# A residual stream kept token-major and added on VectorE, with every engine's list laid anew

## The diff under test

A second copy of the residual, `stream`, lies token-major in SBUF. It is loaded from a token-major copy of the input, and each closing adds the projection to it on VectorE and normalises it in place. The identity products go. The second attention's output bias is added to the stream by GpSimd in the network's tail, so its products go too, and so does the memset of the row of ones. ScalarE's copy of the sum out of PSUM goes. All lists of `ORDERS` are laid anew, those of the last stage too.

```diff
     def close_tensor(self, pe, layer):
...
             for t in range(2):
-                ts, y = slice(P * t, P * t + P), self.misc[:, D * t:D * t + D]
-                nc.tensor.matmul(y, self.o_sb[:, ts], w["wo"][:, :], start=True, stop=False)
-                if not rotary:
-                    nc.tensor.matmul(y, self.ones_row[:, :], self.wo_bias[:, :], start=False, stop=False)
-                mm = nc.tensor.matmul(y, self.xT[:, first + P * t:first + P * t + P],
-                                      self.consts["ident"][:, :], start=False, stop=True)
+                mm = nc.tensor.matmul(self.misc[:, D * t:D * t + D], self.o_sb[:, P * t:P * t + P], w["wo"][:, :],
+                                      start=True, stop=True)
             mm.then_inc(self.y_done, 1)
...
     def close_vector(self, dve, layer):
         for m in self.batches(layer):
+            y = self.stream[m % BATCH]
+            dve.wait_ge(self.y_done, m + 1)
+            dve.wait_ge(*self.stream_ready(m))
+            self.nc.vector.tensor_tensor(y, self.misc[:, 0:2 * D].rearrange("p (t d) -> p t d", t=2), y,
+                                         ALU.add).then_inc(self.y_taken, 1)
+            yield
             dve.wait_ge(self.y_taken, m + 1)
-            self.ln.find_stats(self.nc, dve, self.y_sb, m + 1)
+            self.ln.find_stats(self.nc, dve, y, m + 1)
             yield
-            at_least(dve, self.zt_done, m)
-            self.ln.apply(self.nc, dve, self.y_sb, m + 1)
+            self.ln.apply(self.nc, dve, y, m + 1, y)
...
     def close_scalar(self, act, layer):
...
-            act.wait_ge(self.y_done, m + 1)
-            at_least(act, self.ln.z_ready, 2 * m)
-            nc.scalar.copy(self.y_sb[:, :, :], self.misc[:, 0:2 * D].rearrange("p (t d) -> p t d", t=2)).then_inc(self.y_taken, 1)
-            yield
...
 class GeluNetwork:
...
-    TAIL = "y 0, y 1, stats 0, rstd 0, apply 0, turn 0, take 0, stats 1, rstd 1, apply 1, turn 1, take 1"
+    TAIL = "y 0, y 1, sum 0, stats 0, rstd 0, apply 0, turn 0, take 0, bias 0, sum 1, stats 1, rstd 1, apply 1, turn 1, take 1, bias 1"
...
-                    mm = nc.tensor.matmul(self.psy[h][:, t, :], self.of_half(h)[:, P * t:P * t + P],
-                                          self.consts["ident"][:, :], start=False, stop=True)
...
+            if kind == "sum":
+                nc.vector.tensor_tensor(y, self.psy[h], y, ALU.add).then_inc(self.summed, 1)
...
+            elif kind == "bias":
+                nc.gpsimd.tensor_tensor(self.stream[h], self.stream[h], bias, ALU.add).then_inc(self.biased, 1)
...
+                sp.dma_start(stream_all[:, :, :, :], d["x_tokens"].rearrange("(b t p) d -> p b t d", b=BATCH, p=P)).then_inc(stream_in, 16)
```

More of the change, by code:

```diff
@@ L93, with __init__ @@
 class Normaliser:
-    def __init__(self, sb, sems, consts, tiles, prefix=""):
+    def __init__(self, sb, sems, consts, tiles, prefix="", own_z=True):
         self.tiles, self.consts = tiles, consts
@@ L99, in __init__ @@
         self.var_eps, self.rstd = sb(prefix + "var_eps", [P, tiles]), sb(prefix + "rstd", [P, tiles])
-        self.z = sb(prefix + "z", [P, tiles, D])
+        self.z = sb(prefix + "z", [P, tiles, D]) if own_z else None
         self.bn_done, self.mv_done, self.eps_added, self.rstd_done, self.z_ready = sems(
@@ L124, in find_rstd, with apply @@
                                 ALU.pow).then_inc(self.rstd_done, 1)
-    def apply(self, nc, dve, y, n):
+    def apply(self, nc, dve, y, n, z=None):
         dve.wait_ge(self.rstd_done, n)
@@ L129, in apply @@
         for t in range(self.tiles):
-            nc.vector.tensor_scalar(self.z[:, t, :], y[:, t, :], self.mean_var[:, t, 0:1], self.rstd[:, t:t + 1],
+            nc.vector.tensor_scalar((self.z if z is None else z)[:, t, :], y[:, t, :], self.mean_var[:, t, 0:1], self.rstd[:, t:t + 1],
                                     ALU.subtract, ALU.mult).then_inc(self.z_ready, 1)
@@ L158, with __init__ @@
 class Attention:
-    def __init__(self, nc, early, sb, sems, psum, consts, xT, weights, x_ready):
+    def __init__(self, nc, early, sb, sems, psum, consts, xT, stream, weights, x_ready, stream_ready):
         self.nc, self.consts, self.xT, self.weights, self.x_ready = nc, consts, xT, weights, x_ready
+        self.stream, self.stream_ready = stream, stream_ready
         self.qk_terms = early("qk_terms", [P, 2, 2, SEQ])
@@ L170, in __init__ @@
         self.v_bias, self.v_mask = sb("v_bias", [P, D]), sb("v_mask", [P, D])
-        self.wo_bias, self.ones_row = sb("wo_bias", [P, D]), sb("ones_row", [P, P])
+        self.wo_bias = sb("wo_bias", [P, D])
         self.first_exp = sb("first_exp", [P, 1])
@@ L189, in __init__ @@
         self.o_sb = sb("o_sb", [P, SEQ])
-        self.y_sb = sb("y_sb", [P, 2, D])
-        self.ln = Normaliser(sb, sems, consts, 2)
+        self.ln = Normaliser(sb, sems, consts, 2, own_z=False)
         bank = lambda i, n=1: psum[:, BANK * i:BANK * (i + n)]
@@ L201, in __init__ @@
         self.w_in = [sems(f"w_in{layer}") for layer in range(2)]
+        self.bias_in = (self.w_in[1], 16 * self.N_LOADS[1])
         self.qk_weights_in, self.cos_sin_in = sems("q_weights_in", "k_weights_in"), sems("cos_sin_in")
@@ L223 @@
     N_LOADS = (2, 9)
-    N_MADE = 4
+    N_MADE = 3
     def heads_of_v(self, m):
@@ L248, in load @@
             sp.dma_start(self.v_mask[:, :], w["mask_v"].to_broadcast([P, D])).then_inc(self.w_in[layer], 16)
-            sp.dma_start(self.wo_bias[:, :], w["bo"]).then_inc(self.w_in[layer], 16)
+            sp.dma_start(self.wo_bias[:, :], w["bo"].to_broadcast([P, D])).then_inc(self.w_in[layer], 16)
     def stacked(self, m, part):
@@ L362, in project_vector @@
             nc.vector.tensor_tensor(self.v_bias[:, :], self.v_bias[:, :], self.v_mask[:, :], ALU.mult).then_inc(made, 1)
-            nc.vector.memset(self.ones_row[:, :], 1.0).then_inc(made, 1)
-            dve.wait_ge(made, 4)
+            dve.wait_ge(made, self.N_MADE)
         yield
@@ L576, in close_tensor @@
     def close_tensor(self, pe, layer):
-        nc, w, rotary = self.nc, self.w[layer], layer == 0
+        nc, w = self.nc, self.w[layer]
         for m in self.batches(layer):
@@ L583, in close_tensor @@
             self.take_misc(pe, (self.y_taken, m + 1))
-            first = SEQ * (m % BATCH)
             for t in range(2):
-                ts, y = slice(P * t, P * t + P), self.misc[:, D * t:D * t + D]
-                nc.tensor.matmul(y, self.o_sb[:, ts], w["wo"][:, :], start=True, stop=False)
-                if not rotary:
-                    nc.tensor.matmul(y, self.ones_row[:, :], self.wo_bias[:, :], start=False, stop=False)
-                mm = nc.tensor.matmul(y, self.xT[:, first + P * t:first + P * t + P],
-                                      self.consts["ident"][:, :], start=False, stop=True)
+                mm = nc.tensor.matmul(self.misc[:, D * t:D * t + D], self.o_sb[:, P * t:P * t + P], w["wo"][:, :],
+                                      start=True, stop=True)
             mm.then_inc(self.y_done, 1)
@@ L596, in close_tensor @@
             for t in range(2):
-                mm = nc.tensor.transpose(self.misc[:, P * t:P * t + P], self.ln.z[:, t, :], self.consts["ident"][:, :])
+                mm = nc.tensor.transpose(self.misc[:, P * t:P * t + P], self.stream[m % BATCH][:, t, :], self.consts["ident"][:, :])
             mm.then_inc(self.zt_done, 1)
@@ L720, with __init__ @@
 class GeluNetwork:
-    def __init__(self, nc, sb, sems, psum, consts, xT, weights, before):
+    def __init__(self, nc, sb, sems, psum, consts, xT, stream, weights, before):
         self.nc, self.consts, self.xT, self.weights, self.before = nc, consts, xT, weights, before
+        self.stream = stream
         self.banks_handed = None
@@ L738, in __init__ @@
         self.parts = [self.w1_parts, self.w2_parts, self.h1_parts, self.h2_parts]
-        self.ln = Normaliser(sb, sems, consts, HT)
+        self.ln = Normaliser(sb, sems, consts, HT, own_z=False)
         self.ps1, self.ps2 = (psum[:, BANK * i:BANK * (i + 1)] for i in (6, 7))
@@ L753, in __init__ @@
         self.tanh_done, self.gelu_done, self.x_written = sems("tanh_done", "gelu_done", "x_written")
+        self.summed, self.biased = sems("summed", "biased")
     N_SCALES = 3 + HB
@@ L857, in tail_tensor @@
                     for k in range(HB):
-                        nc.tensor.matmul(self.psy[h][:, t, :], self.hid2[:, k, first + P * t:first + P * t + P], self.w3[:, k, :],
-                                         start=(k == 0), stop=False)
-                    mm = nc.tensor.matmul(self.psy[h][:, t, :], self.of_half(h)[:, P * t:P * t + P],
-                                          self.consts["ident"][:, :], start=False, stop=True)
+                        mm = nc.tensor.matmul(self.psy[h][:, t, :], self.hid2[:, k, first + P * t:first + P * t + P], self.w3[:, k, :],
+                                              start=(k == 0), stop=(k == HB - 1))
```

(39 more changed lines are left out.)

## The program it belongs to

```python
x = _layernorm(x + _L0_attn_ref(x, w_qkv, w_proj))        # 16 heads, rotary
x = _layernorm(x + _L0_ffn_ref(x, w1_w, w1_s, ...))       # silu gate, two gelus of 512
x = _layernorm(x + _L1_attn_ref(x, head_mask, qkv_w, qkv_b, fc_w, fc_b))
x = _layernorm(x + _L1_ffn_ref(x, L1_ffn_wqkv, ...))      # local attention, gated networks
...
out = out.transpose(0, 2, 1, 3).reshape(N, S, H * hd)
out = jnp.einsum('nsd,ed->nse', out, fc_w) + fc_b         # the bias that the change moves
```

## Baseline

| | before |
|---|---|
| time, median of 3 runs | 435.94 us (435.26 to 436.49) |
| span of the profiled execution, slowest core | 432.7 us (cores 426.3 to 432.7) |
| TensorE busy | 391.9 us, 91% |
| VectorE busy | 334.8 us, 77% |
| ScalarE busy | 299.1 us, 69% |
| GpSimd busy | 186.7 us, 43% |

### Its profile

The page is one execution under the profiler, slowest core; times in us unless marked ns, Lnnn a source line. Parts: engine busy times, 40 slices in busy tenths (PEclk is TensorE's granted clock), DMA queues, the critical chain, the costliest instruction groups (busy, mean ns, idle before and its releaser), DMA issues. The chain is left out here.

```text
span 432.7 us, 10451 instructions; the slowest of 8 cores (426.3 to 432.7 us)
## 1 busy us (share of the span) xinstructions
PE 391.9 (91%) x3772; PEld 276.9 (64%) x3772; DVE 334.8 (77%) x759; ACT 299.1 (69%) x605; POOL 186.7 (43%) x288
## 2 busy tenths in 40 slices
PE   6689977999988999999999799988999999988877
PEld 5444433458875677565446577676777787677676
DVE  4778996884147585989998799998898998966645
ACT  1327774885335474865787788999899998969642
POOL 6277661000010032131586856755858573821102
PEclk9668998999999999999999899999999999999989
DMA  6633231400001112223001161010000101010000
GB/s 159 176 104 117 62 100 22 135 4 2 1 0 41 36 25 55 53 74 85 5 5 25 31 181 39 2 38 3 20 21 14 27 2 39 2 39 14 2 14 24
DMA packets 26929, 19.42 MB, mean 45 GB/s; under 512 B 4192, under 2 KB 23648, under 8 KB 26880
## 3 DMA queue, kind: packets, MB, share of 16 engines
q1 hardware_dynamic: 24288, 17.59, 15.5%
q10 hardware_dynamic: 2592, 1.18, 1.1%
HBM read 8.60 MB, written 0.52 MB: 21 GB/s over the span
## 5 line engine op out<-in xcount | busy, mean ns | idle before, releaser
L608 DVE TENSOR_REDUCE attention_row_max<-psum 128x2 f32<-128x512 f32 x128 | 81.9, 684 | 17.9 <-PE psum L523 17.1
L652 ACT ACTIVATE attention_prob<-psum 128x512 f32<-128x512 f32 x128 | 71.8, 599 | 27.9 <-PE psum L553 23.1
L1505 POOL TENSOR_TENSOR local_qk<-local_terms 128x256 f32<-128x256 f32 x64 | 46.4, 745 | 28.6 <-DVE local_terms L1330 28.5
L1517 POOL TENSOR_TENSOR local_rlength<-local_length_held,base_minus_half 128x8 f32<-128x8 f32 x32 | 53.4, 1669 | 2.7
L1457 ACT ACTIVATE local_prob_q<-psum,local_bias,local_rlength 128x128 f32<-128x128 f32 x128 | 48.6, 468 | 4.6 <-DVE local_bias L1365 4.3
L85 PE MATMUL psum<-local_w_qkv_parts,local_shifted_parts 128*128 128x512 f32 x144 | 46.1, 431 | 4.0 <-DVE local_terms L1330 1.5
L85 PE MATMUL psum<-network_hid,network_h_parts 128*128 128x512 f32 x192 | 47.2, 399 | 0.1
L553 PE MATMUL psum<-attention_q_stack,attention_k_stack 64*128 64x256 bf16 x256 | 41.6, 280 | 4.9 <-ACT attention_prob L652 2.3
L523 PE MATMUL psum<-attention_k_stack,attention_q_stack 64*128 64x256 bf16 x256 | 40.8, 283 | 3.3 <-DVE attention_row_max L608 1.9
L1330 DVE TENSOR_TENSOR local_terms<-psum,local_rotary 128x512 f32<-128x512 f32 x64 | 41.0, 682 | 0.8 <-ACT local_squares L1416 0.7
L85 PEld LDWEIGHTS psum<-network_hid,network_h_parts 128*128 128x128 f32 x192 | 35.1, 188 | 9.6 <-issue 1.7
(11 more groups left out here) (203 smaller groups left out, 955.2 us busy)
## 6 DMA issues: line engine op xcount, KB each, us to landing
attention_q_stack<-attention_qk_part SPq DMA_DIRECT2D x48, 64.0 KB, 2.0
attention_k_stack<-attention_qk_part SPq DMA_DIRECT2D x30, 64.0 KB, 2.0
local_v_middle<-local_v SPq DMA_DIRECT2D x12, 132.0 KB, 2.3
local_w_qkv<-in_local_w_qkv SPq DMA_DIRECT2D x2, 768.0 KB, 6.3
attention_k_stack<-attention_qk_part ACTq DMA_DIRECT2D x18, 64.0 KB, 2.3
network_whole<-in_ffn_h SPq DMA_DIRECT2D x1, 1024.0 KB, 6.1
network_hid<-in_ffn_h SPq DMA_DIRECT2D x1, 1024.0 KB, 5.6
gated_w<-in_gated_w SPq DMA_DIRECT2D x2, 384.0 KB, 4.0
```

What stands on the lines that cost most here:

```text
L608: self.nc.vector.tensor_reduce(self.row_max[m % 2][:, :, 2 * u + e], self.scores_q[e], AX.X, ALU.max).then_inc(self.max_found, 1)
L652: self.nc.scalar.activation(self.prob[u % 4][:, e, :, :], self.scores_k[e], ACT.Exp, scale=float(HD) ** -0.5).then_inc(self.exp_done, 1)
L1505: nc.gpsimd.tensor_tensor(to[:, :, e, :], own[:, :, e, :], other[:, :, 1 - e, :], ALU.add).then_inc(self.added, 1)
L1517: nc.gpsimd.tensor_tensor(self.rlength[m % T_RING][:, use, :], self.length2_held[:, use, :], self.consts["minus_half"][:, 0:LHEADS], ALU.p ...
```

## Forecast, written ahead of the run

In the attentions and network TensorE is fullest, VectorE close behind, so neither alone sets the end. 3.6 us gained on the path, about 1 us given back by VectorE's sums: net 2.6 us, so 433.3 us, between 428.5 and 438.5.

## On the chip

Run time went up by 5.1%.

The kernel after takes 457.67 us (median of 4 runs, 454.12 to 459.23) against 436.14 us for the kernel before on the same chip. The ratio is 1.0508, with a 95% interval of 1.045 to 1.0565: 5% slower, 24 us above the forecast.

A forecast was written before the change was run, and what follows sets the result against it.

The forecast's parts named there:

- The new lists: plus or minus 2 us, in the last stage: Last (gated) stage: the same work after new lists, taken as plus or minus 2 us.
- TensorE loses 64 instructions, 7.1 us: Both attentions and the network: 64 bias and identity matmul instructions go at 0.11 us each, 7.1 us, half in second attention.
- VectorE gains 12 sums of 0.42 us, 5.0 us less a little: Eight sums at the attentions' closings, four at the network's tail: 5.0 us added, less a little as normalising reads SBUF.
- 1.8 us on the path in the network, half of 3.6 in the second attention, nearly nothing in the first: Removed products' share counted as shortening the path, by stage: 3.6 us in total, before about 1 us given back.
- The strongest way to the other side: VectorE's sums, 438.5 us: 168 to 250 us: sums cost 2.5 to 5 us in full, delaying row maxima; new order another microsecond; slower's chance 0.24.

## Looking back

### Why the prediction was wrong

**The cause.** The kernel is 5.1% slower because of its new lists, not because of the moved additions. With the new lists and the old arithmetic it took 457.62 us, ratio 1.0537; with the new arithmetic and the old lists 436.63 us, ratio 1.0072. The largest single part is the order of SyncE's DMA issues: put into the kernel before alone, that list costs 2.7% (445.48 us). Taken out of the kernel after, together with two VectorE pieces that wait for the moved loads, it gives back 2.4 of the 5.1 points (445.72 us, ratio 1.0268), with TensorE's instruction order untouched. The mechanism is in the trace: 2 MB of the network's weights are issued at 7 us ahead of the first attention's stacks, the 64 KB copies of queries and keys that its score products read. These then take 7 to 8 us from issue to landing instead of 2. TensorE stands 8.2 us before its first scores, which start 7.3 us late. The first closing (the projection, sum and normalising that end a batch of an attention) is 14.75 us late, the last 19.5. With SyncE's list alone changed, the first scores were 7.8 us late, the first closing 11.5 and the last 10.2. The wait at the first scores is shown by moving the loads: with only two 256 KB loads of the network ahead of the stacks they started at 18.8 us again. How the rest of the list's price divides, between the slower clock and the later places where a small transfer stands behind a block of loads, was not separated.

**How the rest divides.** With the first attention's five lists of before, the kernel after took 443.19 us, ratio 1.0179. So the lists of the later stages cost about 1.1 points (1.0179 over 1.0072), and the order of the first attention's pieces on the computing engines about 0.9 (1.0268 over 1.0179). The intervals of neighbours overlap, so the two small shares are estimates; the second also holds the later part of SyncE's list. The mirror agrees: with only the first attention's lists new, the kernel took 452.72 us, ratio 1.04, 3.3 points above the arithmetic's 1.0072. Which pieces make the small shares was not tried.

**The new lists: plus or minus 2 us, in the last stage.** This is the step that failed. The prediction gave its whole sum to the arithmetic and put the new lists of the first attention at nothing. The lists cost about 20 us (19 us over the new arithmetic, 23 to 24 over the old), some 14 of them before the first closing, a stretch that it did not look at. The last stage, where it had put its 2 us, took 5.2 us longer on the median of the cores (190.4 against 185.2). The evidence was in the diff: SyncE's list began with "network 3" where it had been "network 1", and the second attention's loads stood 8th instead of after five halves of row maxima. The profile before shows its DMA engines busy for 62% of the first 20 us, so the room was small.

**TensorE loses 64 instructions, 7.1 us.** The count was right (3772 to 3708). With the old lists TensorE's busy time fell by 2.8 us only, 391.9 to 389.1. Busy time sums overlapping matmuls at two clocks, so the two figures are not the same quantity; what counts is the next point.

**VectorE gains 12 sums of 0.42 us, 5.0 us less a little.** Right: the eight at the attentions' closings took 0.415 us each, and its busy time rose by 4.1 us, 334.8 to 338.9.

**1.8 us on the path in the network, half of 3.6 in the second attention, nearly nothing in the first.** With the old lists none of it held in full. On the medians of the eight cores the network took 0.8 us less than before, the second attention 1.1 us more, and the first attention ended 1.6 us later. The last closing came 2.3 us later, with TensorE 4.1 us emptier from 168 to 250 us: the freed time went idle. So the sign was wrong with the old lists as well: 0.7% slower where about 0.6% faster was forecast. With the new lists the new arithmetic was quicker than the old by 1.7 us in the network and by 3.6 in the second attention, the sizes of the products removed there, and 2.5 us slower in the last stage. Whether removed products shorten the path depended on the order around them.

**The strongest way to the other side: VectorE's sums, 438.5 us.** That is 2.6 us above the time before, and with the old lists the kernel was 0.7%, about 3 us, slower. The size is near, but it was not shown to come by way of the row maxima. It was not the way in which the measured 457.67 us arose.

**Three mends that gave nothing.** In the kernel after, issuing all weights of the network and the second attention behind the first stacks (460.42 us), issuing all but two 256 KB ones behind them (461.5 us), and moving one more VectorE piece later with these (461.1 us) each cleared the wait aimed at, or part of it, and made another: 14.3 us for a stack that ScalarE issues behind a weight's cast, 10.3 us of VectorE before a masking, 13.7 us for the row maxima behind the loads. The order of the loads and the order of the pieces that use them have to be laid together. Only putting all of SyncE's issues back in the order of before gave time back.

**The clock made it dearer.** While TensorE starved, its granted clock averaged 0.63 from 20 to 40 us and 0.68 from 40 to 60 (0.74 and 1.00 before); from 34 to 45 us it was 0.50, the lower of the two levels, 1.2 GHz, though TensorE was busy for 10.2 of these 11 us. The 64x256 scores took 0.39 us then and 0.27 at the upper level, 2.4 GHz. The Trainium skill's "TensorE: Matmul & The Clock Gate", part "The HAM clock gate", says that the gate follows how busy the array has been recently. The trace agrees in that the lowest slices come with and after the 8.2 us of idleness. How much of the 15 us is the clock was not separated.

### What to carry to other kernels

When a diff relays the order of the work, price the order first. Compare the first loads of each queue, and for each bulk load moved forward ask which small transfer now lands behind it and which engine waits for that. An in-order list ties a load to its first consumer on every engine, so a load can be put later only with its consumers. Products taken from the fullest engine pay only where it is also the one waited for; a row of milestones, one per stage and as medians over the cores, tells whether a loss arises at the change or before it.

### What the runs showed of the hardware

- **Small transfers beside megabyte loads.** A 64 KB transfer within SBUF landed in a median of 2.0 us in the kernel before (issued from 10 to 30 us) and of 7.9 us with only SyncE's list changed (from 10 to 24 us). It was so on ScalarE's queue too, which had none of the loads: up to 24 us, `k_stack` took a median of 2.3 us in before, 6.8 with SyncE's list changed and 7.2 in after. The Trainium skill's "DMA: Bandwidth & Descriptors", section "Queues, rings and completion order", says that the SyncE and ScalarE queues have a ring each on the same 16 DMA engines, and that an engine takes turns between rings, a packet at a time. The trace agrees in that the second queue gave no shelter.
- **Issuing can itself stall.** In the kernel after with the larger loads issued behind the first batch's stacks and two VectorE pieces moved later, with about 2.5 MB issued in the 9.5 us before (a 1 MB, a 512 KB, two 256 KB and smaller ones), SyncE took 5.48 us to issue one 256 KB load (0.43 us for its like in after), and the row maxima behind it waited for that as well.
